# Second attention: second sequence's projections between the norm's chunks, GpSimd's order, reciprocals as Ln and Exp

## What was changed

1. Projections of sequence 1: PE multiplies them chunk by chunk between the centring and the mean of the norm's last four chunks, and VectorE multiplies the banks by the rotary table directly (`turn`); before, ScalarE copied the banks to SBUF (`hold`) and GpSimd multiplied there. GpSimd keeps the addition.
2. GpSimd: only the queries of sequence 2 are rotated before the first `offsets`, the keys after it; sequence 3 is rotated right after the second `offsets` and ahead of the values of the third group. ScalarE's parts of sequences 2 and 3 stand in later slots, and the order of the norm's steps changes.
3. SyncE: in the first group the load of the fourth group stands ahead of the stores of sequence 2 and of the first output pieces; denominators are sent before numerators.
4. Reciprocals: exp(-ln(x)) on ScalarE over 512 columns twice for each sequence. At the end ScalarE's queue sends the last numerators itself.

```diff
         o_read = [sem("o_read0"), sem("o_read1")]
-        s_rden, s_scaled, s_added = sem("rden"), sem("scaled"), sem("added")
+        s_lden, s_rden, s_scaled = sem("lden"), sem("rden"), sem("scaled")
         SETS, LOADS, WLOADS = 3, 2 * PARTS, 3 + RING
...
+        def rows_of(n, g):
+            return slice(n % 4 * 32 + g * BD, n % 4 * 32 + (g + 1) * BD)
+
         def first_units():
...
                 else:
-                    sp.wait_ge(turned, 8)
-                    sp.wait_ge(rotated, 4 * (NB - 1))
+                    sp.wait_ge(turned, 16)
+                    sp.wait_ge(rotated, 4 * (NB - 2))
                 cols = slice(half * 512, (half + 1) * 512)
                 for g in range(BG):
-                    to = slice(n % 4 * 32 + g * BD, n % 4 * 32 + (g + 1) * BD)
-                    sp.dma_start(OA[to, b % 2, cols], OS[32 * g:32 * g + BD, n % 2, cols])\
+                    sp.dma_start(DA[rows_of(n, g), b % 2, cols], OS[32 * g + BD:32 * g + 2 * BD, n % 2, cols])\
                       .then_inc(s_back[half][n % 2], 16)
-                    sp.dma_start(DA[to, b % 2, cols], OS[32 * g + BD:32 * g + 2 * BD, n % 2, cols])\
-                      .then_inc(s_back[half][n % 2], 16)
+                if (n, half) != (NG - 1, 1):
+                    for g in range(BG):
+                        sp.dma_start(OA[rows_of(n, g), b % 2, cols], OS[32 * g:32 * g + BD, n % 2, cols])\
+                          .then_inc(s_back[half][n % 2], 16)
...
             rows(0)
-            for w in range(2):
-                store_parts(2, w)
             for n in range(NG):
...
                     store_out(n - 1, 1)
-                if n + 1 < NG:
-                    rows(n + 1)
-                store_out(n, 0)
                 if n == 2:
...
                         store_parts(3, w)
+                if n + 1 < NG:
+                    rows(n + 1)
+                if n >= 1:
+                    store_out(n, 0)
                 if n + RING < NG:
...
                     load(n + RING)
+                if n == 0:
+                    for w in range(2):
+                        store_parts(2, w)
+                    store_out(0, 0)
             store_out(NG - 1, 1)
...
                 if c >= 4:
-                    pe.wait_ge(v_copied, 2 * (c // 2 - 1))
+                    pe.wait_ge(v_copied, 2)
                 pe.matmul(o_ps[c % 2][:, :], keep["mean"][:, :], n_sq[:, c % 2, :], start=True, stop=True)\
...
                     pe.wait_ge(turned, 2 * i + h + 1)
-                elif (b, w) == (1, 0):
-                    pe.wait_ge(turned, 4 + 2 * i + h + 1)
+                elif b == 1:
+                    pe.wait_ge(turned, 4 * w + 4 + 2 * h + i + 1 if w else 4 + 2 * i + h + 1)
+                elif (b, w) == (2, 0):
+                    pe.wait_ge(turned, 12 + 2 * h + i + 1)
                 elif b:
-                    pe.wait_ge(held, 4 * (b - 1) + 2 * (w - 1) + i + 1)
+                    pe.wait_ge(held, 4 * (b - 2) + 2 * (w - 1) + i + 1)
                 pe.matmul(s2_ps[i][:, h * 512:(h + 1) * 512], W[:, 2 * w + i, :], XN[:, b, h * 512:(h + 1) * 512],
...
                 pe.wait_ge(s_w, 16 * WLOADS)
-                pe.wait_ge(n_ln, min(2 * b + 4, NCH))
+                pe.wait_ge(n_ln, NCH if b else 4)
                 wait(pe, v_copied, 2 * b)
...
-            def projections(b, w):
+            def projections(w):
                 for i in range(2):
                     for h in range(2):
-                        product(b, w, i, h)
+                        product(0, w, i, h)
...
                 mean(c)
-            projections(0, 0)
+            projections(0)
             for c in range(2, 4):
                 centre(c)
-            projections(0, 1)
+            projections(1)
             for c in range(2, 4):
...
             value_product(0)
-            for c in range(4, 6):
+            for c in range(4, 8):
+                w, h = divmod(c - 4, 2)
                 centre(c)
-            projections(1, 0)
-            for c in range(4, 6):
+                for i in range(2):
+                    product(1, w, i, h)
                 mean(c)
-            projections(1, 1)
-            for c in range(6, 8):
-                centre(c)
             value_product(1)
-            for c in range(6, 8):
-                mean(c)
             pe.wait_ge(n_out, NCH)
...
                 if (n, j, g) == (0, 0, 0):
-                    pe.wait_ge(held, 4 * (NB - 1))
+                    pe.wait_ge(held, 4 * (NB - 2))
                 if (j, g) == (0, 0):
...
                 else:
-                    act.wait_ge(p3, (0 if b == 1 else 2) + w + 1)
+                    act.wait_ge(p3, 2 + w + 1)
                 for i in range(2):
...
                 square(c)
-            for c in range(2, 4):
-                rstd(c)
+            rstd(2)
             first_part(0, 1)
...
                 second_part(0, w)
+            rstd(3)
             copy_values(0)
-            for c in range(4, 6):
+            for c in range(4, 8):
                 square(c)
-            for c in range(4, 6):
                 rstd(c)
-            hold(1, 0)
-            hold(1, 1)
-            for c in range(6, 8):
-                square(c)
+            first_part(1, 0)
             copy_values(1)
-            for c in range(6, 8):
-                rstd(c)
+            first_part(1, 1)
             hold(2, 0)
             for w in range(2):
-                first_part(1, w)
+                second_part(1, w)
+            hold(2, 1)
             copy_values(2)
-            hold(2, 1)
-            for w in range(2):
-                second_part(1, w)
             for w in range(2):
...
             copy_values(3)
-            for w in range(2):
-                first_part(2, w)
             act.wait_ge(n_out, NCH)
+
+            def inverse(b, half):
+                cols = slice(half * 512, (half + 1) * 512)
+                for i in range(2):
+                    act.wait_ge(s_back[half][i], 32 * BG * (2 * b + 2))
+                act.activation(DA[:, b % 2, cols], DA[:, b % 2, cols], ACT.Ln).then_inc(s_lden, 1)
+                act.wait_ge(s_lden, 2 * b + half + 1)
+                act.activation(DA[:, b % 2, cols], DA[:, b % 2, cols], ACT.Exp, scale=-1.0).then_inc(s_rden, 1)
...
                             for w in range(2):
+                                first_part(2, w)
+                        if (n, j, g) == (0, 6, 0):
+                            for w in range(2):
                                 second_part(2, w)
-                        if (n, j, g) == (1, 1, 1):
+                        if (n, j, g) == (1, 5, 0):
                             for w in range(2):
                                 first_part(3, w)
-                        if (n, j, g) == (2, 1, 1):
+                        if (n, j, g) == (1, 7, 0):
                             for w in range(2):
                                 second_part(3, w)
+                        if n % 4 == 1 and n > 1 and j in (2, 3) and g == 0:
+                            inverse(n // 4 - 1, j - 2)
                         if (j, g) == (5, 0):
...
             copy_out(NG - 1, 1)
+            act.wait_ge(o_read[1], NG)
+            act.wait_ge(s1_mm, s1_at["out", NB - 3, 1] + 1)
+            for g in range(BG):
+                act.dma_start(OA[rows_of(NG - 1, g), (NB - 1) % 2, 512:], OS[32 * g:32 * g + BD, (NG - 1) % 2, 512:])\
+                   .then_inc(s_back[1][(NG - 1) % 2], 16)
+            for half in range(2):
+                inverse(NB - 1, half)
...
+            def turn(b, w, i, h):
+                half = slice(h * 512, (h + 1) * 512)
+                dve.wait_ge(ab_mm, 8 * b + 4 * w + (2 * h + i if b else 2 * i + h) + 1)
+                wait(dve, p3, (w + 1) * b)
+                dve.tensor_tensor((TA, TB)[i][:, w, half], s2_ps[i][:, half], rope[:, 2 * w + i, half], ALU.mult)\
+                   .then_inc(turned, 1)
+
             def turn_and_add(w):
                 dve.wait_ge((s_wq, s_wk)[w], 16 * 4)
-                for i, dst in enumerate((TA, TB)):
+                for i in range(2):
                     for h in range(2):
-                        half = slice(h * 512, (h + 1) * 512)
-                        dve.wait_ge(ab_mm, 4 * w + 2 * i + h + 1)
-                        dve.tensor_tensor(dst[:, w, half], s2_ps[i][:, half], rope[:, 2 * w + i, half], ALU.mult)\
-                           .then_inc(turned, 1)
+                        turn(0, w, i, h)
                 dve.wait_ge(turned, 4 * w + 4)
...
                 remainder(w)
+            normed(2)
             for w in range(2):
                 third_part(w)
-            for c in range(2, NCH):
+            normed(3)
+            for c in range(4, NCH):
+                w, h = divmod(c - 4, 2)
+                for i in range(2):
+                    turn(1, w, i, h)
                 normed(c)
...
-            def denominators(b, lo, hi):
-                half = lo // 512
```

(49 more changed lines are left out.)

## The program it belongs to

```python
x = x + _L0_attn_b_ref(_layernorm(x, axis=-1), Wq, Wk, Wv, Wo)

def _L0_attn_b_ref(x, Wq, Wk, Wv, Wo):
    Q = split_heads(jnp.einsum('bsd,od->bso', x, Wq))
    K = split_heads(jnp.einsum('bsd,od->bso', x, Wk))
    V = split_heads(jnp.einsum('bsd,od->bso', x, Wv))
    Q = _apply_rope(Q, cos, sin)      # x * cos + x_perm * sin
    K = _apply_rope(K, cos, sin)
    logits = jnp.einsum('bhnd,bhmd->bhnm', Q, K) * scale
    logits = jnp.where(causal, logits, -jnp.inf)
    probs = jax.nn.softmax(logits, axis=-1)
    attn = jnp.einsum('bhnm,bhmd->bhnd', probs, V)
    attn = attn.swapaxes(-3, -2).reshape(*x.shape[:-1], D)
    return jnp.einsum('bsd,od->bso', attn, Wo)
```

## The kernel as it stood

| | before |
|---|---|
| median of 3 runs | 2334.87 us (2330.69 to 2345.4) |
| profiled execution, its own time | 2331.8 us |
| its span | 2330.0 us |
| PE busy | 2106.8 us (90%) |
| DVE busy | 1815.8 us (78%) |
| ACT busy | 1386.5 us (60%) |
| POOL busy | 1175.6 us (50%) |

### Its profile

How to read it: one execution, slowest core, us unless ns; L and a number is a source line. 1 busy time by engine, 2 the same in 40 slices (tenths; PEclk the granted TensorE clock), 3 DMA queues, 4 the chain that set the end, 5 groups by cost and what they waited for, 6 DMA issues and landing times. The chain is left out here.

```text
span 2330.0 us, 45158 instructions
## 1 busy us (share of the span) xinstructions
PE 2106.8 (90%) x16918; PEld 1085.9 (47%) x16918; DVE 1815.8 (78%) x2394; ACT 1386.5 (60%) x3463; POOL 1175.6 (50%) x533
## 2 busy tenths in 40 slices
PE   5687899999999998787999989996899999999997
PEld 2233555555555553332333333333455555555553
DVE  5785899989899983464777787735798989899994
ACT  5564566666666664444655556463576676666663
POOL 0215787777777771342100000005777777777770
PEclk9798999999999999988999999897999999999999
DMA  2003211112111111211211111102211111111111
GB/s 60 0 1 82 69 33 42 42 33 46 33 42 42 33 33 51 89 54 31 74 51 33 47 49 44 35 12 78 71 37 37 43 36 44 37 35 45 34 36 42
DMA packets 85564, 101.16 MB, mean 43 GB/s; under 512 B 13305, under 2 KB 59329, under 8 KB 83045
## 3 DMA queue, kind: packets, MB, share of 16 engines
q1 hardware_dynamic: 82981, 96.64, 15.6%
q10 hardware_dynamic: 2368, 1.64, 0.3%
HBM read 35.98 MB, written 8.39 MB: 19 GB/s over the span
## 5 line engine op out<-in xcount | busy, mean ns | idle before, releaser
L831 POOL TENSOR_TENSOR ffn_RN<-ffn_SS,ffn_mhalf 128x16 f32<-128x16 f32 x128 | 372.5, 2910 | 282.3 <-DVE ffn_SS L777 281.8
L1884 DVE TENSOR_REDUCE attn_b_NX<-attn_b_s 128x1 f32<-128x512 f32 (+3 forms) x608 | 384.4, 659 | 152.9 <-PE attn_b_s L1609 148.5
L1816 ACT ACTIVATE attn_b_PT<-attn_b_s 128x1024 f32<-128x1024 f32 (+3 forms) x352 | 298.3, 870 | 237.3 <-PE attn_b_s L1640 232.7
L825 POOL TENSOR_TENSOR ffn_QK<-ffn_T 128x1024 f32<-128x1024 f32 x128 | 421.4, 3292 | 19.9 <-DVE ffn_T L725 19.6
L576 ACT ACTIVATE ffn_PB<-ffn_s,ffn_NM 128x128 f32<-128x128 f32 x1024 | 359.9, 385 | 102.2 <-DVE ffn_NM L747 102.2
L612 ACT ACTIVATE ffn_SQ<-ffn_w 128x1024 f32<-128x1024 f32 x128 | 131.0, 1024 | 311.8 <-DVE ffn_T L725 311.5
L819 POOL TENSOR_TENSOR ffn_PB<-ffn_PB,ffn_RDEN 128x1024 f32<-128x1024 f32 x128 | 243.7, 1904 | 23.7 <-DVE ffn_RDEN L710 23.7
L367 PE MATMUL ffn_w<-ffn_Wqkv,ffn_H 128*128 128x512 f32 x512 | 245.4, 602 | 9.1 <-ACT ffn_SQ L612 5.6
L1609 PE MATMUL attn_b_s<-attn_b_KS,attn_b_QS 72*128 72x512 bf16 (+3 forms) x768 | 223.8, 339 | 12.8 <-DVE attn_b_NX L1884 9.7
L576 ACT ACTIVATION_READ_ACCUMULATOR ffn_PB<-ffn_s,ffn_NM 128x1 f32 x1024 | 230.9, 225 | 0.0
L741 DVE TENSOR_TENSOR ffn_QK<-ffn_QK,ffn_RN 128x1024 f32<-128x1024 f32 x128 | 221.4, 1730 | 0.4 <-POOL ffn_RN L831 0.3
(11 more groups left out here) (242 smaller groups left out, 3801.0 us busy)
## 6 DMA issues: line engine op xcount, KB each, us to landing
ffn_Voff<-ffn_Vcur SPq DMA_DIRECT2D x248, 128.0 KB, 2.3
attn_b_QS<-attn_b_qk_parts SPq DMA_DIRECT2D x48, 192.0 KB
attn_b_KS<-attn_b_qk_parts SPq DMA_DIRECT2D x48, 192.0 KB
ffn_H<-ffn_Y SPq DMA_DIRECT2D x64, 128.0 KB, 2.4
ffn_H<-ffn_U SPq DMA_DIRECT2D x64, 128.0 KB, 2.5
attn_b_qk_parts<-attn_b_RP SPq DMA_DIRECT2D x8, 768.0 KB, 3.8
ffn_rope<-in_ffn_rope_dram SPq DMA_DIRECT2D x4, 1024.0 KB, 7.8
attn_b_rope<-attn_b_OS SPq DMA_DIRECT2D x256, 16.0 KB
```

Source lines behind the costliest of these rows:

```text
L825: pool.tensor_tensor(QK[:, x % 2, :, :, :].rearrange("p c q k -> p (c q k)"), T1[:, :, :, :].rearrange("p c h k -> p (c h k)"), T2[:, :, : ...
L831: pool.tensor_tensor(RN[:, x % 2, :], SS[:, x % 2, :], mhalf[:, :], ALU.pow).then_inc(rnorm, 1)
L1816: act.activation(PT[:, j % 2, g:g + pack, 0:width], s2_ps[k % 2][:, 0:pack * pitch].rearrange("p (q w) -> p q w", q=pack)[:, :, 0:width], ...
L1884: dve.tensor_reduce(NX[:, m % 2, c, g:g + pack, i], s1_ps[k % 2][:, 0:pack * (hi - lo)].rearrange("p (q w) -> p q w", q=pack), AX_X, ALU.m ...
```

## Timing with the edit

Run time went down by 2.7%.

The changed kernel takes 2274.74 us, median of 4 runs (2272.3 to 2282.15), against 2339.16 us for the kernel before beside it (2330.69 to 2345.4): a ratio of 0.973, 95% interval 0.969 to 0.977. In the later comparisons the kernel before ran at 2329.75 and 2331.34 us. The prediction was 2287 us, between 2274 and 2307: the measured time lies 0.7 us inside the fast end of that range. The profiled execution took 2274.0 us.

What follows compares the result with a forecast made beforehand. TensorE and VectorE alternate through two score banks, 32.2 us a group; the change acts where that loop stands still. Terms 19 + 5 + 8 + 12 + 4 = 48 us off 2334.9 gave 2287 us, between 2274 and 2307.

Steps and rivals of the forecast that it cites:

- the two terms of the start: Start of the second attention: norm's second half 5 us, then start of the groups another 8 us.
- Second and third groups: Groups taking 45.6 and 40.2 us: waits for ScalarE's parts and the fourth group's load vanish, 19 of 21.4 us gained.
- GpSimd's rotation ahead of the values: Second and third groups: rotating sequence 3 earlier, with ScalarE's parts later and the load first, ends both waits; 19 us together.
- The closing pairs: Groups that close a sequence: four VectorE reciprocals, 7 us, move to ScalarE, output product stays; about 4 us each, 12.
- The second term: Start of the groups: sequence 2's keys after the first offsets and shorter ScalarE and GpSimd queues give 8 us.
- sequence 2's keys no longer ahead of the first offsets: Start of the groups: this GpSimd order, with less in ScalarE's and GpSimd's queues, was to give 8 us.
- The tail: End of the stage: 256-column reciprocals wait for the last transfers; shorter transfers and functions give 4 us.
- The rival: ScalarE's insertions hold banks 8 us in five groups, norm turns serial: 50 us back, about 2337; chance within 1% 0.09.

## Afterwards

### Why the prediction was right in the sum and where its terms missed

**The main cause.** The kernel went from 2339.2 to 2274.7 us because TensorE stopped standing still, and with that lost less to its low clock, in two kinds of place: the second and third groups of heads, where two waits hung on one rotation by GpSimd, and the groups that close a sequence, where VectorE's reciprocals held up the maxima that TensorE waits for. The kernel before lost 85.8 - 64.5 = 21.3 us in the second and third groups and 29.4 us in the three closing pairs (the two groups in which a sequence is divided, projected and added, three times), over undisturbed groups of 32.24 us each. The change took back 20.3 and 23.15 of these; with 7.0 us at the stage's start and 4.6 at its end, and 1.4 in the other groups, that is the 56.4 us by which the stage shrank. The forecast was 48. That the sum came within 8.4 us is in part luck: the closing pairs gave 11.15 us more than their term, the two terms of the start 6 us less.

**Second and third groups: the size held (19 us forecast, 20.3 measured), one of its three named causes did not.** The prediction named three causes: GpSimd's rotation behind the values, ScalarE's parts in too early a slot, and the load of the fourth group behind an output store. ScalarE stood in its queue for parts that GpSimd had not rotated, 9.8 us on TensorE, and behind that lay the load, queued after the store which waited for the same rotation. Moving ScalarE's parts later, alone, gave nothing: the wait for the load grew from 4.8 to 18.2 us. Moving the load alone gave 7.9 us in these groups. Both together gave 21.1 us, with GpSimd's order as it was. So "GpSimd's rotation ahead of the values" was not needed: the rotation ended 28.1 us after the second group's offsets began before, and 27.0 after the change. What counted is that ScalarE asks for it later and that the load no longer hangs on it. The changed kernel's third group still takes 1.0 us more than an undisturbed one, since ScalarE's second parts of the last sequence now stand in it and TensorE waits for them:

```profile
PE attn_b_s L1640 <- ACT attn_b_PT L1820: 1.0, 1, 1.0
```

**The closing pairs: the term mis-sized (12 us forecast, 23.15 measured).** The prediction saw 11 us of excess in the first pair and 7 us of VectorE's reciprocals, took 4 us of them as gained, and kept about 7 us as the cost of the output product and of ScalarE's insertions. That remainder is the mis-sized step: product, additions and insertions together cost 2.1 us a pair. With the reciprocals alone moved to ScalarE the three pairs took 66.5 us each, against 64.5 for two plain groups, and the kernel went from 2329.75 to 2307.93 us. The rest was the reciprocals: TensorE starved beside them (in the second pair, at full clock, it waited 5.1 us for VectorE's maxima, and 0.4 us in a pair with the reciprocals moved), and where its clock fell as well they cost more than their own 7.0 us. The kernel before, in stretches of 5 us: first pair, then second pair (columns: TensorE, weight loads, VectorE, ScalarE, GpSimd busy, then TensorE's granted clock, DMA share, GB/s).

```profile
1210.00:1215.00 5.00, 3.65 (x25) 1.23 (x23) 5.00 (x8) 1.99 (x3) 0.00 (x0) 1.00 0.23 85
1215.00:1220.00 5.00, 3.81 (x32) 1.29 (x30) 4.19 (x7) 2.55 (x4) 0.00 (x0) 1.00 0.11 44
1220.00:1225.00 5.00, 4.93 (x20) 1.65 (x21) 2.68 (x5) 1.41 (x2) 0.00 (x0) 0.50 0.00 0
...
1350.00:1355.00 5.00, 3.65 (x26) 1.23 (x23) 5.00 (x8) 1.90 (x3) 0.00 (x0) 1.00 0.25 88
1355.00:1360.00 5.00, 3.90 (x32) 1.30 (x30) 4.19 (x7) 2.64 (x4) 0.00 (x0) 1.00 0.13 49
1360.00:1365.00 5.00, 4.84 (x41) 2.17 (x42) 4.23 (x8) 2.32 (x3) 0.52 (x3) 1.00 0.00 0
```

VectorE is busy 5.00 of 5 us where its reciprocals stand, TensorE only 3.65; then the clock of the first pair is granted at 0.50, its 1.2 GHz level, while the second pair runs through the same work at 1.00 (2.4 GHz). What decides between the two is not shown. The whole pairs show the price. The second and the third of the kernel before:

```profile
1329.70:1401.30 71.60, 65.14 (x496) 25.59 (x488) 57.26 (x89) 38.78 (x49) 2.77 (x11) 1.00 0.13 42
1465.80:1541.50 75.70, 71.00 (x496) 27.66 (x490) 57.28 (x88) 38.87 (x49) 2.77 (x11) 0.91 0.08 24
```

Against the 66.6 us without reciprocals on VectorE, the 7.0 us of them cost 71.6 - 66.6 = 5.0 us at full clock, and 9.0 to 9.1 where the clock fell. With half of them moved a pair cost 69.2 us at full clock, 2.6 above 66.6 for 3.5 us of VectorE: the same 0.7 us for 1 us; and there too the clock fell in two pairs (72.3 and 70.8 us). By the Trainium skill (VectorE: DVE Perf Modes, "First, the fixed hardware budget") a reciprocal runs as an iterative divide with a repeat count of 8; the trace agrees that it is dear: 1739 ns for 256 columns, where the multiplication of 512 takes 684. The exponential pair on ScalarE needed no table load between Ln and Exp, as the Trainium skill has it (ScalarE: Activation LUTs, "Table sets: the hidden batching unit", where one set holds both); the trace shows 623 and 629 ns for 512 columns, and no load in the stage after its first.

**The start: two terms, 5 and 8 us forecast, 4.0 and 3.0 measured.** The norm's second half went from 24.4 to 19.4 us, counted from its first centring product, as forecast; but it begins 1.1 us later in the stage: ScalarE now takes the fourth chunk's logarithm behind its copies of sequence 0's parts, and TensorE stands 4.5 us for it ahead of the values' product. Its end is no longer set by the norm: the first score product waits for the load of its keys.

```profile
957.12 0.22 PE L1611 MATMUL attn_b_s<-attn_b_causal,identb 128*128 128x128 bf16 x1 [1.72 <-DMA attn_b_KS<-attn_b_qk_parts]
```

The second term failed at the step "sequence 2's keys no longer ahead of the first offsets". The 3.0 us gained lie ahead of them, between the first score product and the end of the first group's minimum (35.8 us before, 32.7 after), and most of them in one instruction: VectorE's first minimum took 2.35 us in the kernel before, beside a GpSimd multiplication of the same length, and 0.19 us in the changed one, where GpSimd is idle. The two go together in every trace: 2.33 to 2.36 us in the kernel before and in the five edited forms of it in which GpSimd still multiplies there, 0.19 us in the two kernels where it is done by then.

```profile
998.28 2.35 DVE L1894 TENSOR_TENSOR attn_b_NM<-attn_b_NX 128x32 f32<-128x32 f32 x1
```

TensorE's 3.7 us wait for GpSimd's offsets is gone, yet from the end of the first group's minimum to the second group's offsets nothing is gained: 37.3 us before, 37.5 after. The clock is low in both kernels. Before (first fence) and after (second):

```profile
1004.00:1006.00 2.00, 0.00 (x0) 0.00 (x0) 0.00 (x0) 0.67 (x1) 1.84 (x4) 0.75 0.00 0
1006.00:1022.00 16.00, 15.19 (x56) 5.67 (x57) 8.88 (x14) 7.60 (x9) 5.16 (x6) 0.50 0.01 3
1022.00:1024.00 2.00, 1.87 (x16) 0.88 (x12) 1.58 (x3) 1.52 (x2) 2.00 (x2) 0.99 0.00 0
```

```profile
992.00:994.00 2.00, 1.25 (x7) 0.39 (x7) 2.00 (x5) 0.00 (x0) 2.00 (x2) 1.00 0.00 0
994.00:1014.00 20.00, 19.77 (x74) 7.18 (x74) 11.28 (x18) 9.65 (x10) 4.37 (x2) 0.50 0.01 2
1014.00:1016.00 2.00, 1.88 (x12) 0.63 (x9) 0.94 (x2) 0.28 (x1) 0.00 (x0) 0.84 0.00 0
```

Before, it stood at 0.50 for 16 us behind a stretch in which TensorE did nothing; after, for 20 us behind one in which it was busy 1.25 of 2 us, waiting for VectorE's maxima. The product that waits for the offsets starts 3.7 us behind the end of the minimum, against 6.0 before, 2.3 us sooner; four more us at half the clock cost 2 us, an estimate from these rows. What the wait gave back the longer low stretch took. That the order was not the lever is shown: with the keys rotated ahead of the offsets again the offsets came at 77.7 us of the stage, against 77.85 in the changed kernel and 89.5 in the one before, since GpSimd, freed of the multiplications of sequence 1, has the time. That kernel's median was 2278.0 us against 2274.7; its third group was 6 us longer at a clock of 0.50, and whether the order had a part in that stays open. That the low clock is the reason why nothing was gained is read from the two traces, not from a run of its own.

**The tail: 4 us forecast, 4.6 measured.** Before, VectorE, the last steps: two pieces of reciprocal, the second two, the last addition to X. After, ScalarE's own transfers and the last Ln, and VectorE's last addition (start us, us).

```profile
1574.14 3.36 DVE L1907 RECIPROCAL attn_b_rope<-attn_b_rope 128x256 f32<-128x256 f32 x2 [30.21 <-DMA attn_b_rope<-attn_b_OS]
1579.53 3.36 DVE L1907 RECIPROCAL attn_b_rope<-attn_b_rope 128x256 f32<-128x256 f32 x2 [1.30 <-DMA attn_b_rope<-attn_b_OS]
1585.85 0.69 DVE L1919 TENSOR_TENSOR X<-attn_b_s,X 128x512 f32<-128x512 f32 x1 [1.63 <-PE attn_b_s L1664]
```

```profile
1515.81 3.66 ACTq L1850 DMA_DIRECT2D attn_b_rope<-attn_b_OS  x4
1521.46 0.63 ACT L1801 ACTIVATE attn_b_rope<-attn_b_rope 128x512 f32<-128x512 f32 x1 [0.59 <-DMA attn_b_rope<-attn_b_OS]
```

```profile
1525.71 0.69 DVE L1938 TENSOR_TENSOR X<-attn_b_s,X 128x512 f32<-128x512 f32 x1 [1.20 <-PE attn_b_s L1669]
```

From the last copy out of the banks to the last addition it was 15.2 us, and is 10.6. With the reciprocals alone moved the tail fell by 2.1 us; the other 2.5 us belong to the rest of the change there (last numerators sent by ScalarE's queue, denominators first) and were not taken apart.

**The rival** was that ScalarE's insertions hold the banks, that the norm becomes a serial chain, and that 50 us come back. Little of it shows: with Ln and Exp between the exponentials a closing pair lies 2.1 us over two plain groups, product and additions included; the moved parts cost 1.0 us in the third group; and TensorE is busy 16.8 of 19.3 us in the norm's second half, against 17.8 of 25.2 before, behind the one wait of 4.5 us for ScalarE.

### What to carry to other kernels

When one queue waits, ask which other queue waits for the same event behind it: here two waits hung on one rotation, the single repairs gained -0.3 and 7.9 us, both together 21.1. Work on the engine that feeds TensorE cost most of its own time here (0.7 us for 1 us at full clock) plus what TensorE's clock lost behind it (up to 4 us a pair), so size it from groups with and without that work at each granted clock, not by its busy time alone. Before crediting a new order on an engine, see whether the rest of the change leaves that engine idle there anyway: GpSimd stood idle for 11.2 us ahead of the first offsets.

### What the runs showed of the hardware

The same work runs with or without a fall of TensorE's clock. In the kernel before the second closing pair took 71.6 us at 1.00, and its first and third 75.6 and 75.7 at 0.93 and 0.91; in the kernel with ScalarE's parts and the load moved, whose closing work is the same, all three took 75.6 to 75.7 us. That is up to 4 us a place, and may account for a part of the spread of the kernel before, 2324 to 2345 us. In the third group of the changed kernel the clock stayed at 1.00 behind a wait of 1.0 us; with only GpSimd's order undone it fell to 0.50 for 13.4 us behind the same wait. The changed kernel's closing pairs no longer hold TensorE up and agree within 0.1 us.
VectorE's first minimum over 128x32 took 2.35 us beside a GpSimd multiplication of 128x1024 that ran for the same 2.35 us, and 0.19 us where GpSimd was idle (six traces with it, two without).
Four DMA issues took 3.66 us on ScalarE's queue, and four of the same size 2.62 us on SyncE's.
